# Last batch's experts in a decoder layer: windows of 64 sorted rows in place of 128, and the buffers they use

## The chip, the core and the metric

The kernel runs on one NeuronCore of a Trainium2 chip. The metric is the device time of one execution in microseconds. In texts and rows, PE is TensorE, DVE is VectorE, ACT is ScalarE, POOL is GpSimd and SP is SyncE. "PEld" are TensorE's weight loads, "PEldq" is TensorE's sequencer: register operations, register loads and waits.

## What is computed

A pre-norm decoder layer on `x` of 4 batches by 256 tokens by 256 channels: causal attention with 16 heads and top-4 chunk selection, a cross-attention-like product, and a mixture of 32 masked experts with top-1 routing. The change touches the experts alone:

```python
logits = einsum('bsd,ed->bse', layernorm(x), router_w)
top1_w, top1_idx = max(softmax(logits)), argmax(softmax(logits))
w_q = clip(round(weight / 0.5), -1, 1) * scale[:, None]
for e in range(32):                       # expert_masks: 32 x 256 x 256
    y = einsum('bsi,oi->bso', x, w_q * expert_masks[e])
    out = where(top1_idx == e, y * top1_w, out)
x = x + out
```

Each token needs one expert's 256x256 weights. The kernel sorts tokens by expert, so that each expert's tokens stand together.

## The kernel before

**Two groups.** Tokens of the batches 0 to 2 (six tiles of 128 sorted rows, `NA` = 6) are the first group. Each of its 37 segments (`SEGS`: 5 tile borders and 32 experts) takes one tile of 128 sorted rows, masked by DVE (`stage`), as the weights of four matmuls (two halves of the precision, `part`, by two halves of the channels, `kc`) over the expert's 256 output columns, and adds into the sums `sums_flat` (PSUM banks 0 to 2) at an address taken from a register (`multiply`, L1366). Tokens of the last batch (256 rows) are the second group. There the roles are swapped (`last_segment`, L1421): the expert's 128x128 block is the weight, and the moving operand is a window of 128 sorted rows of `last_x`, 256 columns wide because the high and the low half of each value stand side by side (`x`). A segment is four matmuls: two halves `o` of the output channels by two `kc`.

**Sliding windows.** Rows are sorted, so an expert's window begins at its first row and is written over all that the window covers; later experts write over what is theirs, since they come later. A window may not cross the middle of the 256 rows, where a PSUM bank ends: an expert that begins ahead of it and ends behind it is multiplied twice, once as the "edge" segment at a fixed place (`4 * P`), ahead of the loop over experts. The data have gaps of zero columns (POOL clears `last_x` at the start, L328) to run over. `HALVES` gives banks 4 and 5 to `o` = 0, banks 6 and 7 to `o` = 1.

**Order at the end.** PE's program for the last phase is written out by hand. 17 of the first group's segments (`MULTIPLIED_AT`) are done while the last batch's attention output is added, normalised, routed and sorted. Then L1399 multiplies by the permutation `perm` (8 matmuls, into `last_bank` 3 and 4); DVE makes the tables of starts `last_i` (L1050 to L1055), PE loads them into registers (`load_last`, L1406: the edge's expert, then 16 starts, and the other 16 at `e` = 16), ACT and DVE copy the permuted rows into `last_x` (L581, L274). From there PE takes the edge segment, and then for each expert its last-batch segment and two of the 20 first-group segments that are left (`2 if e < 12 else 1`); these run out at `e` = 9. The 22 experts left run alone.

**Behind the segments.** When the first group's last segment is done, DVE weighs and adds each of its six tiles (`finish`, L1003 and L587) and POOL scatters each to the output (L427). When the last batch's last segment is done (`half_done`), DVE adds the high and low columns (L1071, four reductions), PE transposes the results back (L1438, into `last_bank`), DVE finishes the two tiles, and POOL scatters them.

Of the kernel before, what the change touches and what calls it, by code (L numbers as in the profile page):

```python
# [48 lines left out]
def program(nc, x, ctxT, smask, kmask, wq, wk, wv, wo, xw, ffw, ffscale, masks, tables, consts, causal, out, scratch):  # L49
# [15 lines left out]
    with ExitStack() as ctx:  # L65
# [46 lines left out]
        last_x = sb("last_x", [P, KC, 4 * S], fp16)  # L112
# [21 lines left out]
        last_i = sb("last_i", [P, E_N + 1], i32)  # L134
# [47 lines left out]
        last_start, last_edge, last_place = small[:, 432:464], small[:, 464:465], small[:, 496:498]  # L182
# [3 lines left out]
        banks = pb("banks", [P, 8, 512])  # L186
        proj = banks[:, 0:2]
        sc = banks[:, 2:6]
        ot = banks[:, 6]
        y_flat = banks[:, 7]  # L190
        y = y_flat.rearrange("p (t n) -> p t n", t=TT)

        sums_flat = banks[:, :, :].rearrange("p b n -> p (b n)")[:, 0:NA * H]
        sort_bank = (0, 1, 3)
        last_bank = (3, 4)
# [74 lines left out]
        def copy_last_x(copy, kc, done):  # L270

            src = banks[:, last_bank[kc], :].rearrange("p (x t n) -> p t n x", x=2, t=TT)
            dst = last_x[:, kc, :].rearrange("p (t n x) -> p t n x", t=TT, x=2)[:, :, 0:P, :]
            copy(dst, src).then_inc(done, 1)  # L274
# [36 lines left out]
        def _(pool):  # L311
# [16 lines left out]
            nc.gpsimd.memset(last_x[:, :, :].rearrange("p k n -> p (k n)"), 0.0).then_inc(lb["cleared"], 1)  # L328
# [256 lines left out]
        def _(dve):  # L585
# [364 lines left out]
            def sort_tables():  # L950
# [9 lines left out]
                nc.vector.tensor_scalar(seg_i[:, 0, :], tile_f, float(H), None, ALU.mult)  # L960
# [48 lines left out]
            last_run, last_rank, last_low = early[:, 2384:2448], early[:, 2448:2512], early[:, 2512:2544]  # L1009
# [41 lines left out]
            lc.count(nc.vector.tensor_scalar(last_start[:, 1:E_N], last_ends[:, 0:E_N - 1], float(P), 2.0 * P, ALU.is_ge, ALU.mult))  # L1051
            lc(nc.vector.tensor_scalar(last_low, last_ends, float(P), None, ALU.is_le))
            lc.count(nc.vector.tensor_reduce(last_edge, last_low, AX.X, ALU.add))
            lc(nc.vector.scalar_tensor_tensor(last_i[:, 1:E_N], last_ends[:, 0:E_N - 1], 2.0, last_start[:, 1:E_N], ALU.mult, ALU.add))
            nc.vector.tensor_copy(last_i[:, E_N:E_N + 1], last_edge).then_inc(lb["tables"], 1)  # L1055
# [12 lines left out]
            for s_ in range(TT):  # L1068
                for o in range(2):
                    half = banks[:, HALVES[o] + s_, :].rearrange("p (n x) -> p n x", x=2)  # L1070
                    i = nc.vector.tensor_reduce(last_yT[:, o, s_, :], half[:, 0:P, :], AX.X, ALU.add)  # L1071
                i.then_inc(lb["yT"], 1)
            for t in range(TT):
                dve.wait_ge(lb["y_in_bank"], t + 1)
                finish(NA + t, banks[:, last_bank[t], 0:H])
# [3 lines left out]
        def _(pe):  # L1079
# [123 lines left out]
            def body(b, first, last):  # L1203
                for l in range(STEPS):
# [69 lines left out]
                    if last and l == AT_COLUMNS:  # L1274
                        sort_columns()
                        pe.wait_ge(tl["tables"], 1)
                        out_at.extend(load_seg(mybir.EngineType.PE, 0, 0, E_N, (NA - 1) * H))
# [78 lines left out]
            for m in range(3):  # L1356
# [3 lines left out]
            def multiply(j):  # L1360
# [3 lines left out]
                for part in range(2):  # L1364
                    for kc in range(KC):
                        i = mm(sums_flat[:, (j + 1) * H:(j + 2) * H] if e < 0 else sums_flat[:, bass.ds(out_at[e], H)], staged(j)[:, part, kc, :],  # L1366
# [43 lines left out]
            edge = load_last(E_N, E_N + 1, E_N - 1)[0]  # L1410
            starts = load_last(0, 16, 6 * P)
# [4 lines left out]
            def last_segment(at, weights, mark):  # L1416

                for o in range(2):
                    to = banks[:, HALVES[o]:HALVES[o] + 2, :].rearrange("p b n -> p (b n)")
                    for kc in range(KC):  # L1420
                        i = mm(window(to, at), weights(kc, o), window(last_x[:, kc, :], at), start=(kc == 0), stop=(kc == KC - 1), skip_group_check=True)  # L1421
# [76 lines left out]
```

## Time and profile before

| | us |
|---|---|
| median of 3 runs | 343.77 (342.18 to 345.11) |
| profiled execution, its own time | 343.11 |
| its span, first to last instruction | 341.1 |
| last phase, first matmul behind the register loads to end of span | 308.28 to 341.1 |

The page says what share of the span each engine was busy: PE 89%, PE's weight loads 78%, DVE 68%, ACT 66%, POOL 55%. A matmul's duration holds its way through the array, so that many of them in a row overlap and are worth less than their durations: 88 matmuls of 272 ns each stand in 9.8 us. The slices of the page show where in the 341 us the engines stand still, and "PEclk" the clock granted to TensorE in tenths of 2.4 GHz (9 is 90% or more). The chain of waits, which is followed back from the last instruction, shows which work set the end.

### The profile page before, as it was taken

The page shows a single profiled execution, that of the slowest core. Times are in us where ns is not written, and L with a number is a line of the kernel's source. Part 1 is how long each engine was busy: PE and PEld are TensorE (multiplying, and loading weights), DVE is VectorE, ACT ScalarE, POOL GpSimd, SP SyncE. Part 2 cuts the span into 40 slices and gives each one's busy share as a digit, 9 for nine tenths or more (in the row PEclk, how much of TensorE's full clock was granted, in tenths as well). Part 3 has the DMA queues.
Part 4 walks back from the last instruction along what each step waited for, and adds up shares of the span by engine and source line. Part 5 has one row for each costly group of instructions (what it writes and reads, how often), then busy time and mean ns, then how long its engine had stood idle before and what let it go on. Part 6 is the DMA issues. An engine that isn't in the chain of part 4 may idle for free.

```text
span 341.1 us, 7210 instructions
## 1 busy us (share of the span) xinstructions
PE 304.7 (89%) x2184; PEld 265.9 (78%) x2184; DVE 232.6 (68%) x874; ACT 226.8 (66%) x618; POOL 189.2 (55%) x196
## 2 busy tenths in 40 slices
PE   8898899999999989999998999999599986568991
PEld 3576788888889979898888889889598876447880
DVE  3577667855557778758667875768959739898242
ACT  2778899797867887886888698867568664220000
POOL 6476575776647766645687567554535880112062
PEclk9999999999999999999999999999699999999997
DMA  7995024336000000000000000000001120001020
GB/s 237 358 395 104 2 34 91 64 62 126 0 2 0 3 1 2 1 0 0 0 0 0 0 0 2 0 3 2 0 2 48 54 92 0 3 0 57 10 92 31
DMA packets 6252, 16.01 MB, mean 47 GB/s; under 512 B 784, under 2 KB 3024, under 8 KB 6224
## 3 DMA queue, kind: packets, MB, share of 16 engines
q0 software_dynamic: 2192, 7.28, 9.1%
q1 hardware_dynamic: 3728, 7.90, 6.6%
q10 hardware_dynamic: 304, 0.49, 0.5%
q8 instruction: 14, 0.23, 0.3%
q14 instruction: 14, 0.11, 0.1%
HBM read 17.73 MB, written 2.13 MB: 58 GB/s over the span
## 4 chain that ended last, share of the span: by engine, by line
PE 50%; DVE 18%; ACT 14%; issue 10%; POOL 2%; DMA 2%; DVEq 1%; SPq 0%; ACTq 0%; POOLq 0%
PE banks L1180 8%; PE banks L1145 8%; PE banks L1162 6%; PE banks L1421 4%; ACT pp L495 4%; PE banks L1181 3%; PE banks L1151 3%; PE banks L1191 3%; PE banks L1160 3%; PE banks L1366 3%; PE banks L1171 3%; ACT qs L451 3%; DMA experts<-in_wq_dram 2%; ACT oT_hi L444 2%; PE banks L1138 2%
## 5 line engine op out<-in xcount | busy, mean ns | idle before, releaser
L322 POOL TENSOR_TENSOR qs<-qs,tab_sb 128x512 f32<-128x512 f32 (+1 forms) x48 | 54.0, 1125 | 43.5 <-ACT qs L451 43.5
L1180 PE MATMUL banks<-pp,values 128*128 128x256 f32 x128 | 41.1, 403 | 7.0 <-ACT pp L495 5.6
L325 POOL TENSOR_TENSOR qs<-qs 128x512 f32<-128x512 f32 x32 | 41.6, 1300 | 10.4 <-DVE qs L587 6.5
L450 ACT ACTIVATE qs<-banks 64x512 f32<-64x512 f32 (+1 forms) x48 | 25.1, 524 | 28.2 <-PE banks L1145 24.7
L1162 PE MATMUL banks<-kt,qs 128*128 128x264 f32 x128 | 42.5, 414 | 0.0
L1191 PE MATMUL banks<-w_hi,oT_hi 128*128 128x256 f32 x128 | 38.9, 304 | 4.0 <-DVE oT_lo L587 4.0
L382 POOL TENSOR_TENSOR experts<-experts,tern_h 128x512 f16<-128x512 f16 (+1 forms) x32 | 38.8, 1217 | 1.8 <-DVE tern_h L699 1.8
L1191 PE MATMUL banks<-w_lo,oT_hi 128*128 128x256 f32 x128 | 36.1, 282 | 0.0
L1191 PE MATMUL banks<-w_hi,oT_lo 128*128 128x256 f32 x128 | 36.0, 281 | 0.0
L587 DVE TENSOR_TENSOR oT_lo<-banks,oT_hi 128x512 fp32r<-128x512 f32 x32 | 22.1, 691 | 15.3 <-ACT oT_hi L444 15.2
L521 ACT ACTIVATE pp<-pp,small 128x256 f32<-128x256 f32 x64 | 32.2, 503 | 0.0
L502 ACT ACTIVATE pp<-banks,small 128x128 f32<-128x128 f32 x64 | 23.5, 368 | 12.4 <-DVE small L724 12.2
L504 ACT ACTIVATE pp<-banks,small 128x256 f32<-128x256 f32 x64 | 30.6, 479 | 0.0
L724 DVE CUSTOM_DVE_ANT_1 banks<-banks,small 128x256 f32<-128x256 f32 x64 | 26.1, 449 | 5.8 <-DVE small L720 5.8
L729 DVE RECIPROCAL small<-small 128x4 f32<-128x4 f32 x32 | 5.7, 177 | 33.8 <-ACT pp L504 33.8
L1180 PEld LDWEIGHTS banks<-pp,values 128*128 128x128 f32 x128 | 19.6, 193 | 11.6 <-ACT pp L495 8.4
L1145 PE MATMUL banks<-xnT_hi,w_hi 128*128 128x256 f32 x128 | 27.0, 293 | 1.5 <-issue 0.8
L1160 PE MATMUL banks<-kt,qs 128*128 128x128 f32 x128 | 26.8, 291 | 1.7 <-issue 1.6
L1171 PE MATMUL banks<-con_all,pp 128*128 128x128 f32 x192 | 26.5, 274 | 2.0 <-ACT pp L521 1.9
L1191 PEld LDWEIGHTS banks<-w_hi,oT_hi 128*128 128x128 f32 x128 | 24.6, 193 | 4.3 <-issue 2.7
L495 ACT ACTIVATE pp<-banks 128x768 f32<-128x768 f32 x31 | 25.2, 813 | 4.1 <-PE banks L1171 3.5
L1181 PEld LDWEIGHTS banks<-pp,values 128*128 128x128 f32 x128 | 24.6, 192 | 3.4
(224 smaller groups left out, 866.8 us busy)
## 6 DMA issues: line engine op xcount, KB each, us to landing
experts<-in_masks_dram POOLq DMA_DIRECT2D x8, 512.0 KB, 6.9
experts<-in_wq_dram SPq DMA_DIRECT2D x4, 512.0 KB, 13.8
xscore<-scratch_rows SPq DMA_DIRECT2D x4, 264.0 KB, 3.4
experts<-in_wo_dram SPq DMA_DIRECT2D x2, 512.0 KB, 13.4
spill<-in_wo_dram SPq DMA_DIRECT2D x2, 512.0 KB, 13.0
rows<-in_x_dram SPq DMA_DIRECT2D x1, 768.0 KB, 14.8
experts<-in_wk_dram SPq DMA_DIRECT2D x1, 512.0 KB, 4.5
tab_sb<-in_tables_dram SPq DMA_DIRECT2D x1, 512.0 KB, 8.8
```

Of the source, the lines that this page charges most:

```text
L322: nc.gpsimd.tensor_tensor(sw, sw, (sin_sb if width == 1 else sinq_sb)[:, :].unsqueeze(1).to_broadcast([P, width, S]), ALU.mult).then_inc(s ...
L325: nc.gpsimd.tensor_tensor(dst, dst, sw, ALU.add).then_inc(rotation_done, 1)
L382: nc.gpsimd.tensor_tensor(e_ap, e_ap, tern_h[:, :], ALU.mult).then_inc(experts_ready, 1)
L495: nc.scalar.activation(pT[:, :, :], sc[:, 2 * qq:2 * qq + 2, 0:384], ACT.Copy).then_inc(probsT_ready, 1)
L521: last_i = nc.scalar.activation(probs[:, h, P:384], probs[:, h, P:384], ACT.Copy, scale=rsum[q][:, 2 + h:3 + h])
L1145: i = mm(proj[:, bk, h * S:(h + 1) * S], w(f"Q{g}", a)[:, kc * 512 + hh * D:kc * 512 + (hh + 1) * D], (xnT_hi if c == 0 else xnT_lo)[:, kc ...
L1160: mm(bk[:, 0:P], qt[:, q, h, 0:P], kt[:, g % 2, 0:P], start=True, stop=False)
L1162: mm(bk[:, P:P + S + NCH], qt[:, q, h, P:S], kt[:, g % 2, :], start=True, stop=False)
L1171: i = nc.tensor.transpose(sc[:, 2 * q + h, n * P:(n + 1) * P], probs[:, h, n * P:(n + 1) * P], id_sb[:, :])
L1180: mm(ot[:, h * S:(h + 1) * S], values[:, 0, g * D:(g + 1) * D], pT[:, h, 0:S], start=True, stop=False)
L1181: i = mm(ot[:, h * S + P:(h + 1) * S], values[:, 1, g * D:(g + 1) * D], pT[:, h, S:384], start=False, stop=True)
L1191: i = mm(y[:, t, :], (oT_hi, oT_lo)[a][:, h, t * P:(t + 1) * P], w(f"O{l // 2}", c)[:, hh * H:(hh + 1) * H], start=(l == 0 and h == 0 and ...
```

## The change

The last batch's segments take windows of 64 sorted rows (`WIN`), 128 columns of moving operand, in place of 128 rows. There are then four parts (`PARTS_LAST`) that a window may not cross, three edges in place of one, and the tables of starts and edges need more steps on DVE. `last_x` becomes one tensor for each `kc`, and PSUM is declared as two tensors: `banks` (0 to 5) and `wide` (6 and 7). The first group's sums move to banks 3 to 5 (`SUMS`), its last transposes (`sort_bank`) to bank 2, the permuted rows to banks 0 and 1, `o` = 0 of the segments to banks 0 and 1 and `o` = 1 to 6 and 7, and the transposes back to banks 2 and 3 (`out_bank`). A first-group segment follows each of the three edges; two follow each of the experts 0 to 5, one each of the experts 6 to 10. The starts are loaded as 16, then 8 at `e` = 8 and 8 at `e` = 10.

```diff
+WIN = 64
+PARTS_LAST = S // WIN
-HALVES = (4, 6)
+SUMS = 3
...
-        last_x = sb("last_x", [P, KC, 4 * S], fp16)
+        last_x = [sb(f"last_x{k}", [P, 4 * S], fp16) for k in range(KC)]
...
-        banks = pb("banks", [P, 8, 512])
+        banks = pb("banks", [P, 6, 512])
+        wide = pb("wide", [P, 2, 512])
...
-        sort_bank = (0, 1, 3)
-        last_bank = (3, 4)
+        sort_bank = (0, 1, 2)
+        last_bank = (0, 1)
+        out_bank = (2, 3)
+        halves_of = (banks[:, 0:TT, :], wide[:, :, :])
...
-            edge = load_last(E_N, E_N + 1, E_N - 1)[0]
-            starts = load_last(0, 16, 6 * P)
+            edges = load_last(E_N, E_N + PARTS_LAST - 1, E_N - 1)
+            starts = list(load_last(0, 16, 8 * P - 2 * WIN))
...
-                        i = mm(window(to, at), weights(kc, o), window(last_x[:, kc, :], at), start=(kc == 0), stop=(kc == KC - 1), skip_group_check=True)
+                        i = mm(window(to, at), weights(kc, o), window(last_x[kc][:, :], at), start=(kc == 0), stop=(kc == KC - 1), skip_group_check=True)
...
-                return flat[:, at:at + 2 * P] if isinstance(at, int) else flat[:, bass.ds(at, 2 * P)]
-
-            last_segment(4 * P, lambda kc, o: experts[:, bass.ds(edge, 1), kc, o * P:(o + 1) * P].rearrange("p a n -> p (a n)"), False)
+                return flat[:, at:at + 2 * WIN] if isinstance(at, int) else flat[:, bass.ds(at, 2 * WIN)]
+
+            for c in range(1, PARTS_LAST):
+                last_segment(4 * WIN * c, lambda kc, o: experts[:, bass.ds(edges[c - 1], 1), kc, o * P:(o + 1) * P].rearrange("p a n -> p (a n)"), False)
+                multiplies(done[0] + 1)
             for e in range(E_N):
-                if e == 16:
-                    starts = load_last(e, e + 16, 6 * P)
-                last_segment(starts[e % 16], lambda kc, o: experts[:, e, kc, o * P:(o + 1) * P], e == E_N - 1)
-                multiplies(done[0] + (2 if e < 12 else 1))
+                if e in (8, 10):
+                    starts = starts + list(load_last(len(starts), len(starts) + 8, 8 * P - 2 * WIN))
+                last_segment(starts[e], lambda kc, o: experts[:, e, kc, o * P:(o + 1) * P], e == E_N - 1)
+                multiplies(done[0] + (2 if e < 6 else 1))
```

```order
L1421 ISA
L1421 MATMUL banks<-last_x,experts 128x256
L1421 ISA
L1421 MATMUL banks<-last_x,experts 128x256
L1421 ISA
L1421 MATMUL banks<-last_x,experts 128x256 x2
L1438 MATMUL banks<-con_all,last_yT 128x128 x4
```

The same place now; rows are printed with the buffer numbers.

```order
L1434 ISA
L1434 MATMUL banks<-last_x0,experts 128x128
L1434 REGISTER_ALU
L1434 MATMUL banks<-last_x1,experts 128x128
L1434 REGISTER_ALU
L1434 MATMUL wide<-last_x0,experts 128x128
L1434 MATMUL wide<-last_x1,experts 128x128
L1453 MATMUL banks<-con_all,last_yT 128x128 x4
```

Four matmuls of half the columns stand there, and two of the three ISA have become single REGISTER_ALU; the first ISA makes four values, before it made five.

DVE's program between `perm` and the copy of the permuted rows (L274), before: L1050 to L1055 make the tables.

```order
L1049 TENSOR_SCALAR perm<-ffn_sb,small 128x256 x2
L1050 MEMSET last_i 128x1
L1051 TENSOR_SCALAR small<-early 128x31
L1052 TENSOR_SCALAR early<-early 128x32
L1053 TENSOR_REDUCE small<-early 128x1
L1054 SCALAR_TENSOR_TENSOR last_i<-early,small 128x31
L1055 CAST last_i<-small 128x1
```

The same place now.

```order
L1058 MEMSET last_i 128x1
L1060 SCALAR_TENSOR_TENSOR early<-early,con_all 128x96
L1062 TENSOR_SCALAR small<-early 128x31
L1063 TENSOR_REDUCE small<-early 128x3
L1065 SCALAR_TENSOR_TENSOR small<-early,small 128x31 x2
L1066 CAST last_i<-small 128x3
L1067 SCALAR_TENSOR_TENSOR small<-small,early 128x31
L1068 TENSOR_SCALAR last_i<-small 128x31
L819 TENSOR_SCALAR small<-small 128x2
```

Behind the memset, eight operations make the tables where five did; the last of them, on which PE's register loads wait, now depends on the one ahead of it.

## Rows read from the trace of the kernel before

**Rows 1.** The page: PE busy and clock granted, in 40 slices.
```profile
PE   8898899999999989999998999999599986568991
...
PEclk9999999999999999999999999999699999999997
```

**Rows 2.** Chain that ended last, from 305 us: start us, us, what.
```profile
308.28 0.61 PE banks L1366 x4
308.89 0.87 PE banks L1421 x8
309.76 0.87 PE banks L1366 x8
...
322.43 9.63 PE banks L1421 x88
...
332.07 1.42 DVE last_yT L1071 x4
...
334.62 0.96 POOL out_dram L427
...
335.88 0.96 POOL out_dram L427
```

**Rows 3.** PE sequencer's register operations of one window each, ns min/median/max.
```profile
L1421 PEldq FUSED_REGOPS  x48: 46/46/69, 324.1 to 330.6; - x48
...
L1421 PEldq FUSED_REGOPS  x47: 46/51/74, 308.4 to 322.2; - x47
...
L1366 PEldq FUSED_REGOPS  x21: 37/42/42, 308.2 to 319.9; - x21
...
L245 PEldq ALU_OP  x40: 32/32/42, 82.5 to 205.0; - x40
```

**Rows 4.** Register loads on the PE sequencer, by line.
```profile
L1406 PEldq TENSOR_LOAD <-last_i x3: 312/1107/1111, 306.7 to 323.0; - x3
...
L262 PEldq TENSOR_LOAD <-seg_i x2: 612/1467/2322, 271.7 to 274.1; - x2
```

**Rows 5.** PE in order of time, two places with shorter matmuls.
```profile
275.68 0.22 PE L1163 MATMUL banks<-ct_bf,id_bf 128*128 128x128 bf16 x1
275.74 0.33 PE L1160 MATMUL banks<-kt,qs 128*128 128x128 f32 x1
...
303.76 0.20 PE L1390 MATMUL banks<-last_oh,ct_bf 128*128 128x64 bf16 x1 [1.80 <-DVE last_oh L587]
303.80 0.19 PE L1391 MATMUL banks<-last_oh,ct_bf 128*128 128x64 bf16 x1
303.85 0.50 PE L1366 MATMUL banks<-experts,pp 128*128 128x256 f16 x3
```

**Rows 6.** Weight loads of the last batch's segments, ns min/median/max.
```profile
L1421 PEld LDWEIGHTS banks<-last_x,experts x132: 95/98/98, 308.6 to 331.7; 128*128 128x128 f16 x128, 128*128 x4
```

**Rows 7.** DVE ahead of the segments, in order of time.
```profile
305.85 0.18 DVE L1051 TENSOR_SCALAR small<-early 128x31 f32<-128x31 f32 x1
...
306.24 0.18 DVE L1054 SCALAR_TENSOR_TENSOR last_i<-early,small 128x31 int32<-128x31 f32 x1
306.46 0.15 DVE L1055 CAST last_i<-small 128x1 int32<-128x1 f32 x1
...
307.06 0.69 DVE L274 CAST last_x<-banks 128x512 f16<-128x512 f32 x1
```

**Rows 8.** POOL out of the last phase, in order of time.
```profile
324.21 0.95 POOL L427 DMA_INDIRECT out_dram<-xscore,tok_u  x1 [14.27 <-DVE xscore L587]
...
330.53 0.96 POOL L427 DMA_INDIRECT out_dram<-xscore,tok_u  x1 [0.30 <-issue]
```

**Rows 9.** Windows of 2 us: PE busy, PEld, DVE, ACT, POOL, PEclk, DMA.
```profile
242.00:244.00 2.00, 0.54 (x2) 0.57 (x3) 1.85 (x9) 0.11 (x1) 1.10 (x3) 0.52 0.00 0
...
302.00:304.00 2.00, 0.23 (x4) 0.23 (x5) 1.71 (x14) 0.53 (x3) 0.00 (x0) 1.00 0.00 0
...
306.00:308.00 2.00, 1.03 (x8) 0.67 (x8) 1.86 (x10) 0.60 (x1) 0.62 (x1) 1.00 0.00 0
```

More of the change, by code:

```diff
@@ L270, in copy_last_x @@
         def copy_last_x(copy, kc, done):
-            src = banks[:, last_bank[kc], :].rearrange("p (x t n) -> p t n x", x=2, t=TT)
-            dst = last_x[:, kc, :].rearrange("p (t n x) -> p t n x", t=TT, x=2)[:, :, 0:P, :]
+            src = banks[:, last_bank[kc], :].rearrange("p (x c n) -> p c n x", x=2, c=PARTS_LAST)
+            dst = last_x[kc][:, :].rearrange("p (c n x) -> p c n x", c=PARTS_LAST, x=2)[:, :, 0:WIN, :]
             copy(dst, src).then_inc(done, 1)
@@ L327, in _ @@
             pool.dma_start(ct_f, causal).then_inc(causal_loaded, 16)
-            nc.gpsimd.memset(last_x[:, :, :].rearrange("p k n -> p (k n)"), 0.0).then_inc(lb["cleared"], 1)
+            for k in range(KC):
+                i = nc.gpsimd.memset(last_x[k][:, :], 0.0)
+            i.then_inc(lb["cleared"], 1)
             pool.wait_ge(consts_loaded, 16)
@@ L1050, in _ @@
             nc.vector.memset(last_i[:, 0:1], 0)
[L1051 to L1052 removed]
+            starts_f, parts_f = last_ends[:, 0:E_N - 1], last_start[:, 1:E_N]
+            lc.count(nc.vector.scalar_tensor_tensor(last_low, last_ends.unsqueeze(1).to_broadcast([P, PARTS_LAST - 1, E_N]), float(P // WIN),
+                                                    bound[:, 0:PARTS_LAST - 1].unsqueeze(2).to_broadcast([P, PARTS_LAST - 1, E_N]), ALU.mult, ALU.is_le))
+            lc(nc.vector.tensor_scalar(parts_f, starts_f, float(WIN), None, ALU.is_ge))
             lc.count(nc.vector.tensor_reduce(last_edge, last_low, AX.X, ALU.add))
[L1054 to L1055 removed]
+            for c in range(2, PARTS_LAST):
+                lc(nc.vector.scalar_tensor_tensor(parts_f, starts_f, float(c * WIN), parts_f, ALU.is_ge, ALU.add))
+            nc.vector.tensor_copy(last_i[:, E_N:E_N + PARTS_LAST - 1], last_edge)
+            lc(nc.vector.scalar_tensor_tensor(parts_f, parts_f, float(WIN), starts_f, ALU.mult, ALU.add))
+            nc.vector.tensor_scalar(last_i[:, 1:E_N], parts_f, 2.0, None, ALU.mult).then_inc(lb["tables"], 1)
             top_weight(LAST)
@@ L1069, in _ @@
                 for o in range(2):
-                    half = banks[:, HALVES[o] + s_, :].rearrange("p (n x) -> p n x", x=2)
-                    i = nc.vector.tensor_reduce(last_yT[:, o, s_, :], half[:, 0:P, :], AX.X, ALU.add)
+                    half = halves_of[o][:, s_, :].rearrange("p (c n x) -> p c n x", c=PARTS_LAST // TT, x=2)
+                    i = nc.vector.tensor_reduce(last_yT[:, o, s_, :].rearrange("p (c n) -> p c n", c=PARTS_LAST // TT), half[:, :, 0:WIN, :], AX.X, ALU.add)
                 i.then_inc(lb["yT"], 1)
@@ L1074, in _ @@
                 dve.wait_ge(lb["y_in_bank"], t + 1)
-                finish(NA + t, banks[:, last_bank[t], 0:H])
+                finish(NA + t, banks[:, out_bank[t], 0:H])
         @block.tensor
@@ L1355, in _ @@
             pe.wait_ge(tl["sortedT"], 2)
-            for m in range(3):
+            for m in range(SUMS, SUMS + 3):
                 mm(banks[:, m, :], id_bf[:, :], zeros_bf[:, :], start=True, stop=False, skip_group_check=True)
@@ L1365, in multiply @@
                     for kc in range(KC):
-                        i = mm(sums_flat[:, (j + 1) * H:(j + 2) * H] if e < 0 else sums_flat[:, bass.ds(out_at[e], H)], staged(j)[:, part, kc, :],
+                        i = mm(sums_flat[:, (j + 1) * H:(j + 2) * H] if e < 0 else all_flat[:, bass.ds(out_at[e], H)], staged(j)[:, part, kc, :],
                                experts[:, bass.ds(extra_e[j], 1), kc, :].rearrange("p a n -> p (a n)") if e < 0 else experts[:, e, kc, :],
```

21 lines of the change are left out of this document (11 added, 10 removed).

## Prediction

> **What bounds the kernel now.** I read the page's slices first: TensorE is busy 80 to 99% of nearly every one, falls to 56% around 290 to 310 us, goes back to 89 to 99% in the last phase, and the last slices are the tail [rows 1]. Then the chain of waits from 305 us on. The reader is to see that from 308.28 to 332 us it is PE matmuls alone: four of L1366 first, then blocks of 8 and 4, in which a segment of four matmuls costs 0.87 / 2 = 0.44 us whichever group it belongs to (8 in 0.87, L1421 or L1366), and at last 88 matmuls of L1421 in 9.63 us, 0.109 us each [rows 2]. Behind them the chain goes through DVE's reductions (332.07) to POOL's two last scatters (334.62, 335.88). So the last phase is bound by the pace of PE's matmuls, and a shorter segment counts in full until something else holds PE back. The candidate is PE's own sequencer, which makes the addresses: 48 of its register operations (16 segments of three) start between 324.1 and 330.6 us, so 6.5 / 47 = 0.137 us from one to the next. They take 46, 46 and 69 ns, 54 on average, which leaves about 0.084 us between one's end and the next one's start, for the dispatch and the matmuls between [rows 3]. Three of them make 0.41 us a segment: just under the matmuls' 0.436.
>
> **The change, part by part.**
>
> *Start of the phase: later by 0.80 us.* DVE's five table operations run from 305.85 to 306.61 (306.46 + 0.15), 0.152 us each [rows 7]. Now there are eight. At the same mean they cost 0.46 us more; if each waited for the one before it, as L1055 at 306.46 waits for L1054 at 306.24 (0.22), 8 x 0.22 = 1.76, 1.0 more. Walking through the new order, where five of the eight hand-overs are dependent and two operations have 96 elements for 32, I get 1.41 us: +0.65. Then the register load of the edges: one value takes 312 ns and 16 take 1,107 (L1406), 5 take 612 and 32 take 2,322 (L262) [rows 4]. Between 1 and 5 values that is 75 ns a value, so three edges cost 0.46, +0.15. PE's matmuls begin right behind these loads, and the DVE work behind the tables moves by the same 0.65: the copy at 307.06 ends at 308.40 in place of 307.75, still ahead of the loads' end, so it costs nothing more.
>
> *Segments beside the first group: -1.66 us.* Before, the edge and the experts 0 to 9 (11 segments) stand among 20 of the first group's: 31 x 0.436 = 13.52 us. Now 3 + 11 = 14 short ones stand among the same 20. The pace of a 128-column matmul with its weight load isn't in the trace for fp16, but its neighbours are: a bf16 one of 128 columns (L1163) starts at 275.68 and the next matmul at 275.74, to two digits 0.06, where half of 0.109 is 0.055; and two of 64 columns start 0.04 and 0.05 apart, each with its own weight load [rows 5]. I take 0.056: 14 x 4 x 0.056 = 3.14, with 8.72 for the first group 11.86. Here the sequencer keeps up: an expert with one first-group segment costs it 0.37 (next step) + 0.126 (42 ns and the 0.084 gap, L1366 in [rows 3]) = 0.50 against 0.66 of matmuls. Bounds for the matmul: 0.056 and today's 0.109.
>
> *Experts alone: -2.2 us.* Before, 22 x 0.436 = 9.60. Now 21 remain, 0.224 us of matmuls each, but the sequencer needs one fused operation of four values (between 46 ns for three and 69 for five: 57) and two single ones (32 ns, L245 in [rows 3]), and three gaps: 57 + 64 + 3 x 84 = 0.37 us. So **the sequencer is the bound here**, and only 0.066 of the 0.212 us per segment is won: 21 x 0.37 = 7.8 us. From that comes off what the sequencer is ahead. It had issued 47 operations by 322.2 (4 for the edge, three for each expert: it stood at expert 14), whose matmuls run at 322.26 + 4 x 0.436 = 324.0: ahead by 1.8 us, 17 matmuls [rows 2, 3]. 17 to 18 matmuls of the new mixture (4 x 0.056 + 4 x 0.109, mean 0.083) are 1.5 us. Two loads of eight values, at e = 8 and 10, cost about 0.75 us each, between 0.61 for five and 1.11 for 16 [rows 4], with 0.06 each for the dispatch 1.62, and the experts 8, 9 and 10 take 3 x 0.50 of the sequencer against 3 x 0.66 of matmuls: it loses 1.1 of the 1.5 and is about 0.4 ahead when the experts are alone. 7.8 - 0.4 = 7.4, against 9.6: -2.2. Bounds: loads as short as 0.31 or as long as 1.11 each move it by -0.9 and +0.7; gaps after the single operations of 0.06 in place of 0.084 give -0.9.
>
> *Behind the segments: nothing.* DVE's reductions read as many elements, the transposes and the finishing are the same, and the new banks sit behind waits that stand there anyway (the permuted rows wait for `perm`, the transposes back for the reductions). The clearing of `last_x` as two halves is at the start, POOL's work of no other size. POOL could take a gain away: six scatters begin at 324.21 and the sixth ends at 331.49 [rows 8]; with 0.30 to the next it is free at 331.8. They hang on the first group's end, which moves by +0.80 - 1.66 = -0.86, so POOL is free at 330.9. The seventh is asked for at 334.62 - 3.06 = 331.6: still later, so POOL hides nothing yet, but it caps the whole gain at 334.6 - 330.9 = 3.7 us.
>
> **Sum:** +0.80 - 1.66 - 2.2 = -3.06 us, 343.11 to 340.05 for the profiled execution. The median of the runs is 0.66 above that execution: 343.77 - 3.06 = **340.7**.
>
> At one place a page speaks against the change. The Trainium skill, page "TensorE: Matmul & The Clock Gate", section "Back-to-back issue gap", gives for a stream of weight loads and matmuls about 81 ns per matmul at 128 columns, and 56 only without the loads. By it the mixed stretch would be 14 x 4 x 0.081 + 8.72 = 13.3 us, a gain of 0.3 there, while the experts alone stay bound by the sequencer: an estimate of 341.7 in all. The rows of this trace lean to 56, but hold no stretch of such matmuls.
>
> **Rivals.**
> 1. *The weight load sets the pace of the short matmuls.* A load of these weights is busy 98 ns [rows 6]; at 256 columns it hides under 109. For it speaks that number alone; against it the 0.056, 0.04 and 0.05 of [rows 5]. At 0.098 a matmul: mixed 5.5 + 8.7 = 14.2 (+0.7), alone 21 x 0.392 = 8.2 (-1.4), with the start +0.8: +0.1, 343.9, no change. Near 0.08, halfway, the mixed stretch gains 0.3, the sequencer gets 0.8 ahead in place of 0.4 (7.0, -2.6), in sum -2.1 and 341.7. This one ends **on the other side**: were 128 columns no faster than 256 (0.109), mixed +1.3, alone 21 x 0.436 = 9.16 (-0.4), start +0.8: +1.7, 345.4, slower. It decides from 0.097 us a matmul on.
> 2. *The clock falls.* PE's pause ahead of the phase grows by 0.8 us, behind a thin stretch. In 242 to 244 us, with PE busy 0.54, the granted clock was 0.52, that is 1.2 GHz for nearly all of it; yet in 302 to 304 PE was busy 0.23 and in 306 to 308 1.03, and the clock stayed at 1.00, 2.4 GHz [rows 9]. The spell seen at the lower level makes one slice of 8.5 us a 6 (0.6 to 0.7) [rows 1]: 5 to 7 us at half. The same spell at the start of the phase would cost 2.5 to 3.5 us of matmuls: 343.2 to 344.2.
> 3. *More than that is won, and POOL's scatters become the bound.* If the gaps behind single operations are 0.06, or the loads of eight are short, the reductions come 3.9 us earlier and POOL caps it: -3.7, 340.1.
> 4. *The change gives nothing, since the sequencer was the bound already.* Against it: it was 1.8 us ahead at 322.2, and after its load of 1.1 us the matmuls did not pause (88 in 9.63 us).
>
> **How the numbers follow.** My forecast has 0.62 (its own range 339.8 to 341.5, with the bounds of DVE's tables, the loads and the gaps), rival 1 0.16 (0.05 of it slower than before at all), rival 2 0.08, rival 3 0.13, rival 4 0.01. The runs before lie 2.9 us apart, so a median of a few is uncertain by about 1 us; I let the range run from 339.3, a bit below POOL's cap, to 343.0, and leave out most of rival 1's slow end and rival 2. About 1% (3.4 us) is what a measurement of this kernel can tell from no change. The forecast itself is 0.9%, just within it: a third of its chance and most of rival 3 fall over the line, 0.35 for faster; slower by over 1% needs the clock to fall and a slow pace together, 0.04; 0.61 for within 1%.
>
> **What would show it.** In the changed kernel's trace: the first segment behind the loads at about 309.1 us; a weight-load pace of 0.056 us in the last batch's blocks of four among the first group's; the first group's last matmul at 321.3; from there segments at 0.37 us, with idle time on PE put down to its sequencer, and the last matmul near 328.7; the single register operations at 32 ns with about 0.08 between; POOL's seventh scatter at 331.5 with about 0.6 us of idle ahead of it. The forecast is wrong if the short matmuls stand 0.08 or more apart, if the experts alone run at 0.3 us or less, if the seventh scatter follows the sixth at once, or if the clock drops behind 309 us.

## The result, and the profile after

| | before | after |
|---|---|---|
| median of the runs, us | 345.21 (341.83 to 349.03, 12 runs) | 342.02 (339.0 to 347.44, 12 runs) |
| profiled execution, us | 343.11 | 342.43 |
| its span, us | 341.1 | 340.5 |

The ratio of after to before is 0.9939, 95% interval 0.9912 to 0.9966: the change makes the kernel 0.3 to 0.9% faster, inside the 1% that was called no change, and less than the 0.9% of the forecast (340.7 / 343.77 = 0.9911). The ratio is taken from the faster executions of each kernel alone; the medians in the table, of all twelve, lie further apart (0.991). The time itself lies in the range and 1.3 us above the forecast; but the forecast was counted from 343.77 us, and before's median was 345.21 this time, so the ratio is what to hold against it. It stands for about -2.1 us (0.0061 of 344) where the sum had -3.06. Two later comparisons gave 0.9993 and 0.994 (e1 and e13 below). Both kernels' runs scatter more than the three runs of before had shown, so the comparison of two profiles needs care: they can differ in where TensorE's clock was low.

The slices of the page, for the changed kernel, show that first.

```profile
PE   7898899999999989999998999999599986567991
...
PEclk9999999999999999999999999999789999997996
```

Around 240 to 255 us stand a 7 and an 8, where [rows 1] has one 6. New is the 7 in slice 37, 306 to 315 us: before had a 9 there. The windows of 2 us in which it lies (PE busy, PEld, DVE, ACT, POOL, PEclk, DMA):

```profile
308.00:310.00 2.00, 0.17 (x2) 0.17 (x3) 2.00 (x6) 0.00 (x0) 1.24 (x2) 1.00 0.00 0
310.00:312.00 2.00, 2.00 (x19) 1.73 (x18) 2.00 (x7) 0.00 (x0) 0.95 (x1) 0.76 0.37 135
312.00:314.00 2.00, 2.00 (x16) 1.61 (x14) 2.00 (x7) 0.00 (x0) 0.00 (x0) 0.50 0.26 53
314.00:316.00 2.00, 2.00 (x21) 1.73 (x20) 1.65 (x6) 0.00 (x0) 0.00 (x0) 0.89 0.28 90
316.00:318.00 2.00, 2.00 (x25) 1.84 (x23) 0.00 (x0) 0.00 (x0) 0.00 (x0) 1.00 0.00 0
```

The granted clock is 0.50, that is 1.2 GHz, for 3.4 us beginning at 311.0. In 312 to 314 PE starts 16 matmuls, in 316 to 318 it starts 25. The chain of waits from 304 us on has it piece by piece (start, duration, what):

```profile
305.69 0.62 DVE perm L1057 x2
...
309.83 0.61 PE banks L1379 x4
...
311.62 0.85 PE banks L1379 x4
...
316.57 0.87 PE banks L1379 x8
...
323.60 0.44 PE banks L1379 x4
...
328.84 0.19 PE banks L1434 x2
329.20 0.19 PE banks L1434 x2
...
331.45 1.42 DVE last_yT L1084 x4
...
333.99 0.96 POOL out_dram L435
...
335.26 0.96 POOL out_dram L435
```

Four first-group matmuls take 0.85 us at 311.62; eight take 0.87 at 316.57, as in [rows 2]. From 323.6 on the experts are alone: `banks` halves (`o` = 0) begin 0.36 us apart (328.84, 329.20), the pace of PE's sequencer. Its operations in that stretch (ns minimum/median/maximum):

```profile
L1434 PEldq ALU_OP  x39: 32/32/32, 323.8 to 330.9; - x39
L1434 PEldq FUSED_REGOPS  x20: 55/55/60, 323.7 to 330.8; - x20
```

In 7.1 us 20 fused and 39 single operations start, three a segment, against three fused ones of 46, 46 and 69 in [rows 3]. POOL's seventh scatter begins after 0.89 us of idle time (in brackets), where the sixth and the eighth begin after the usual 0.30:

```profile
332.15 0.96 POOL L435 DMA_INDIRECT out_dram<-xscore,tok_u  x1 [0.30 <-issue]
333.99 0.96 POOL L435 DMA_INDIRECT out_dram<-xscore,tok_u  x1 [0.89 <-DVE xscore L595]
335.26 0.96 POOL L435 DMA_INDIRECT out_dram<-xscore,tok_u  x1 [0.30 <-issue]
```

**The phase by stages.** All later kernels are compared in this table. The zero is the start of the first `perm` operation on DVE, the last point that all of them share; "first" is the start of the first matmul behind the register loads (it belongs to a first-group segment), "mixed" the time from there to the start of the first group's last matmul, "alone" from there to the start of the last batch's last matmul, "end" the end of the span. "First" and "end" are counted from zero. "Low clock" are the stretches of 1.2 GHz that overlap zero to the last expert matmul, by start (from zero) and length. The names of the runs are those of the experiments below.

| kernel | perm at | first | mixed | alone | end | low clock |
|---|---|---|---|---|---|---|
| before | 305.31 | 2.98 | 13.87 | 9.61 | 35.83 | none |
| after | 305.69 | 4.14 | 13.94 | 7.43 | 34.83 | 5.4, 3.4 |
| e1, e13: after again | 304.21, 305.46 | 4.14, 4.14 | 12.29, 13.94 | 7.40, 7.43 | 33.15, 34.82 | none; 5.4, 3.4 |
| e2, e14: after, idle matmuls | 305.65, 304.30 | 4.15, 5.27 | 12.39, 12.19 | 7.60, 7.61 | 33.45, 34.38 | none; 0.5, 3.4 |
| e3: before, idle matmuls | 304.16 | 4.27 | 13.87 | 9.61 | 37.11 | 0.6, 3.4 |
| e4: before once more | 305.88 | 2.98 | 15.43 | 9.61 | 37.37 | 2.8, 3.4 |
| e5: fixed addresses | 304.82 | 4.15 | 12.39 | 4.75 | 32.75 | none |
| e6: narrow windows, old buffers | 305.97 | 4.15 | 12.41 | 8.20 | 34.07 | none |
| e8, e15: first load of four | 303.89, 305.12 | 3.71, 3.70 | 12.28, 12.36 | 7.41, 7.56 | 32.72, 32.93 | none |
| e9: new buffers alone | 303.97 | 3.06 | 17.18 | 8.30 | 37.92 | 0.4, 6.8 |
| e10: loads recut, idle matmuls | 304.31 | 4.54 | 12.19 | 6.63 | 33.13 | 0.3, 3.4 |
| e11: loads recut | 310.52 | 3.20 | 12.28 | 6.53 | 31.77 | none |
| e12: before, longer pause | 305.91 | 4.77 | 16.21 | 9.62 | 39.96 | 2.8, 6.8 |

The two profiles' difference in this table: +1.16 first, +0.07 mixed, -2.18 alone, -0.05 behind, in sum -1.00; `perm` is 0.38 later, so that the spans differ by -0.6 (341.1 to 340.5).

### The profile page after: what moved, and what is told of

The parts are those of the page before. It is cut to its first block, busy times and chain, and to the rows that moved or that the text cites. A ratio compares the mean times of both kernels' runs of the same rounds, so it can differ in the third digit from the quotient of the medians.

```text
span 340.5 us, 7238 instructions
## 1 busy us (share of the span) xinstructions
PE 301.6 (89%) x2191; PEld 263.6 (77%) x2192; DVE 233.7 (69%) x877; ACT 226.8 (67%) x618; POOL 189.1 (56%) x197
## 4 chain that ended last, share of the span: by engine, by line
PE 53%; DVE 17%; ACT 14%; issue 10%; DMA 2%; POOL 1%; DVEq 1%; SPq 0%; ACTq 0%
PE banks L1158 9%; PE wide L1193 9%; PE banks L1175 6%; ACT pp L503 4%; PE wide L1204 4%; PE wide L1194 4%; PE banks L1164 3%; PE banks L1173 3%; PE banks L1379 3%; PE banks L1184 3%; ACT qs L459 3%; DMA experts<-in_wq_dram 2%; ACT oT_hi L452 2%; PE banks L1151 2%; PE banks L1434 2%
## 5 line engine op out<-in xcount | busy, mean ns | idle before, releaser
L1193 PE MATMUL wide<-pp,values 128*128 128x256 f32 x128 | 41.4, 406 | 7.0 <-ACT pp L503 5.6
L1204 PE MATMUL wide<-w_hi,oT_hi 128*128 128x256 f32 x128 | 38.9, 304 | 4.0 <-DVE oT_lo L595 4.0
L1204 PE MATMUL wide<-w_lo,oT_hi 128*128 128x256 f32 x128 | 36.1, 282 | 0.0
L1204 PE MATMUL wide<-w_hi,oT_lo 128*128 128x256 f32 x128 | 36.0, 281 | 0.0
L595 DVE TENSOR_TENSOR oT_lo<-wide,oT_hi 128x512 fp32r<-128x512 f32 x32 | 22.1, 691 | 15.6 <-ACT oT_hi L452 15.5
L1193 PEld LDWEIGHTS wide<-pp,values 128*128 128x128 f32 x128 | 19.8, 194 | 11.6 <-ACT pp L503 8.4
L1204 PEld LDWEIGHTS wide<-w_hi,oT_hi 128*128 128x128 f32 x128 | 24.7, 193 | 4.4 <-issue 2.7
L1194 PEld LDWEIGHTS wide<-pp,values 128*128 128x128 f32 x128 | 24.7, 193 | 3.5
```

The costliest lines, as they stand in the source:

```text
L1193: mm(ot[:, h * S:(h + 1) * S], values[:, 0, g * D:(g + 1) * D], pT[:, h, 0:S], start=True, stop=False)
L1194: i = mm(ot[:, h * S + P:(h + 1) * S], values[:, 1, g * D:(g + 1) * D], pT[:, h, S:384], start=False, stop=True)
L1204: i = mm(y[:, t, :], (oT_hi, oT_lo)[a][:, h, t * P:(t + 1) * P], w(f"O{l // 2}", c)[:, hh * H:(hh + 1) * H], start=(l == 0 and h == 0 and ...
```

## The experiments

### Is it the changed kernel that loses the mixed stretch, or that execution?

e1 is the changed kernel again, without an edit. e2 puts ten idle matmuls into the pause ahead of the tables' wait, e3 five of them into before.

```diff
+            for _ in range(10):
+                mm(banks[:, 2, :], id_bf[:, :], zeros_bf[:, :], start=True, stop=True)
             pe.wait_ge(lb["tables"], 1)
```

> The changed kernel itself, as the reference of the three beside it. Theory (the pause ahead of the last phase, grown by 1.2 us, lets TensorE's clock fall to 1.2 GHz for 3.4 us behind it, which takes back some 1.7 us): a spell at about 0.5 of the clock again between 310 and 316 us, ratio to before 0.992 to 0.996. Rival (the spell was chance and the missing gain is something else in the mixed stretch): no spell, and the same ratio.

> Ten matmuls of 512 columns on zeros into a free bank (bank 2) stand in the pause between the permuted rows and the first segment; nothing else differs. Clock theory: the granted clock stays at 1.00 from 305 us to the end of the segments, the 31 to 34 segments up to the first group's end take 12.3 us in place of 14.3, the first group ends 1.7 to 2 us earlier, and the ratio to before falls to 0.987 to 0.991 (another 1 to 1.7 us off, the rest taken by the sequencer, which has less lead). Rival: the clock makes no difference to the end, ratio as e1.

> The same for the kernel before: five such matmuls in its shorter pause (into bank 5). Clock theory: its clock stood at 1.00 there, so nothing is won: ratio 0.998 to 1.002. Rival (dummy matmuls help whatever the clock did): as much as e2 against e1.

Measured, against before on the same chip (342.93 us median): e1 343.45 us, ratio 0.9993 (0.9965 to 1.0021); e2 340.61, 0.9929 (0.9903 to 0.9956); e3 343.42, 1.0006 (0.9982 to 1.003). e1's profiled execution was the fastest of its twelve, 339.26 us, and ran without a stretch of 1.2 GHz in the phase, behind a pause of the same length (first 4.14). PE stood still from 306 to 308 us there, and the clock stayed at 1.00:

```profile
306.00:308.00 2.00, 0.00 (x0) 0.00 (x0) 1.90 (x8) 0.13 (x1) 1.03 (x1) 1.00 0.00 0
308.00:310.00 2.00, 1.65 (x19) 1.50 (x20) 2.00 (x7) 0.00 (x0) 1.17 (x2) 1.00 0.18 68
310.00:312.00 2.00, 2.00 (x25) 1.84 (x23) 2.00 (x7) 0.00 (x0) 0.00 (x0) 1.00 0.23 78
312.00:314.00 2.00, 2.00 (x25) 1.84 (x23) 2.00 (x6) 0.00 (x0) 0.00 (x0) 1.00 0.49 133
```

25 matmuls start in two microseconds where the profile of after had 19 and 16, and the mixed stretch is 12.29 us for 13.94: the 3.4 us at 1.2 GHz cost 1.65, half of their length. This pair, before and e1, is the one to read the change from; neither has low clock in the phase: +1.16 first, -1.58 mixed, -2.21 alone, -0.05 behind, **-2.68 us**. In e3's profile the low clock lay on the idle matmuls themselves, so that the first segment waited for them: 4.27 in place of 2.98. For e1 neither forecast held in full: its profile had no low stretch in the phase, as the rival had it, but with it the mixed stretch came back too, so the missing gain was the clock's; and its ratio lies above 0.992 to 0.996. e2's ratio missed the 0.987 to 0.991 of the clock theory, and its profile shows no more than e1's (mixed 12.39 and 12.29); that the idle matmuls help rests on the medians alone. e3 came out as forecast, nothing won.

### Does a longer pause bring the low clock about?

e4 was meant to lengthen before's pause by repeating the load of the edge three times; the values of the repeated loads aren't used, and the trace has one load of the edge as before, so it is **before once more**. e12 does it truly, with the starts in three loads.

```diff
-            starts = load_last(0, 16, 6 * P)
+            starts = [r for a, b in ((0, 3), (3, 8), (8, 16)) for r in load_last(a, b, 6 * P)]
```

> The kernel before with three more register loads of one value in the pause, 0.37 us each: the pause grows by 1.1 us and nothing else. Clock theory: the clock falls behind it in the last phase too, so it costs 1.1 + 1.7 to 3.4 us, ratio 1.008 to 1.013. Rival (pause alone): 1.1 us, 1.003.

> The kernel before with its sixteen starts loaded into TensorE's registers by three loads (3, 5 and 8 values) instead of one; nothing else changes. By the durations seen (0.79, 0.61 and 0.59 us instead of 1.11) the first segment comes 3.9 to 4.1 us behind the first perm operation instead of 2.98: about the pause of the changed kernel in front of before's segments. Theory P, the pause alone: before's time plus 1.0 us, ratio 1.003. Theory C, the longer pause also makes the clock fall to 1.2 GHz in the last phase more often, which cost 1.6 us where it was seen: up to plus 2.6 us, ratio 1.006 to 1.008, and a lower mean clock than before's in most executions. Theory N: the scatter of the clock hides both, ratio within 0.998 to 1.002.

e4 measured 344.39 us, ratio 1.0016 (0.9986 to 1.0046), no difference, and tests neither of its forecasts. Its profile has a use all the same: before, with its short pause, had 3.4 us of 1.2 GHz in the last phase too (mixed 15.43 for 13.87, 1.56 us). The low clock there is not a thing of the changed kernel alone.

e12 measured 346.63 us against 343.44, ratio 1.0081 (1.0047 to 1.0114), so +1.6 to +3.9 us. The load of five values took 1.41 us, not the 0.61 that I had expected from [rows 4], and the pause grew by 1.79. The row of its five loads (minimum/median/maximum) has the one value, the three and the five:

```profile
L1406 PEldq TENSOR_LOAD <-last_i x5: 315/778/1405, 307.3 to 327.7; - x5
```

The chain of e12 starts the phase at 1.2 GHz:

```profile
310.67 1.03 PE banks L1366 x4
311.71 1.71 PE banks L1421 x8
313.41 1.71 PE banks L1366 x8
315.12 0.69 PE banks L1421 x4
315.81 0.87 PE banks L1366 x8
```

Eight matmuls take 1.71 us up to 315, then 0.87. That stretch began at 308.7 us, where e4's began as well, and lasted 6.8 us where e4's lasted 3.4. In e12 5 of 12 executions had a mean granted clock of 0.967 or less, 2 of 17 of before on that chip had 0.968 or less. The ratio's middle is 1.0 us above the pause alone, but its interval takes in the pause alone. That a longer pause calls for more low clock is likely by this and not shown.

### The same question on the changed kernel

e13 is the changed kernel a third time, e14 the one with idle matmuls a second time, e8 and e15 load four values in the first register load in place of three (a fourth column of `last_i` is set to zero for it), which shortens the pause by 0.43 us.

```diff
-            edges = load_last(E_N, E_N + PARTS_LAST - 1, E_N - 1)
+            edges = load_last(E_N, E_N + 4, E_N - 1)
```

> The changed kernel once more, beside the next two. Without a stretch of 1.2 GHz in the last phase it is 2.7 us below before (ratio 0.992); with one in half of the executions, 1.9 (0.9945); with one in nearly all, about 1 (0.997). Earlier comparisons gave 0.9939 and 0.9993.

> The changed kernel with ten idle matmuls in the pause in front of the segments. Theory C, the pause brings the low clock about: 1.5 to 3 us below the changed kernel of this comparison, as before (340.61 against 343.45 us), and a higher mean clock in most executions. Theory S, scatter between comparisons: the two agree within 0.7 us.

> The changed kernel, but the edges are loaded as four values (the fourth a zero) in place of three. In the changed kernel that load took 0.79 us, where one of one value took 0.31, one of five 0.61 and one of eight 0.59. If the time goes by the number of pieces of a power of two, four values take about 0.35 to 0.45 us and the first segment comes 0.35 to 0.45 earlier, at 3.7 to 3.8 us behind the start of perm in place of 4.14. Rival (it goes by where the values stand): 0.8 again.

> The changed kernel with four values in its first register load instead of three, which takes 0.34 instead of 0.79 us; its one profile showed the first segment 3.71 us behind the first permutation instead of 4.14, and the end 0.43 us earlier. Theory C: the shorter pause also leaves the clock high more often, 1 to 2.5 us below the changed kernel of this comparison. Theory S: 0.3 to 0.6 us below it.

Against 343.11 us of before: e13 340.92, ratio 0.994 (0.9909 to 0.9971); e14 340.55, 0.9906 (0.9877 to 0.9935); e15 341.24, 0.995 (0.9911 to 0.9989); e8's single time was 338.52. The load of four values took 342 ns, that of three 787 (the changed kernel's row first, then e8's):

```profile
L1419 PEldq TENSOR_LOAD <-last_i x1: 787/787/787, 307.7 to 307.7; - x1
```

```profile
L1420 PEldq TENSOR_LOAD <-last_i x1: 342/342/342, 305.9 to 305.9; - x1
```

Medians say little here, since the executions come in groups. For the changed kernel (35 executions in three comparisons) the spans are 337.1 to 337.4 us twice, 338.5 to 339.0 eleven times, 339.8 to 340.5 eleven times, 341.5 to 342.2 eight times and 344.0 to 345.5 three times, at a mean clock of 0.99, 0.97, 0.976 to 0.977, 0.966 to 0.967 and 0.957 to 0.96. The third group's profiles (after and e13) agree to 0.01 us in every stage: 3.4 us of 1.2 GHz at 311.0 and 310.9. No profile fell into the second group or the last two, so where those had their low clock isn't known.

From 339.8 us up lie 22 of the 35; with idle matmuls 2 of 21 (e2, e14). By that count idle matmuls go with fewer long executions. By the medians they help in one comparison (2.8 us, e1 and e2); in the other (e13 and e14) they are 0.4 us apart with overlapping intervals, within theory S's 0.7, and theory C's 1.5 to 3 us was missed.

With four values in the load, a pause 0.43 us shorter, 6 of 12 lie from 339.8 - 0.43 us up, about the share of the changed kernel. e15's median is 0.3 us above e13's, so both its forecasts were missed, C's and S's: the 0.43 us that e8's and e15's traces show don't show in the median.

The traces say what goes ahead of a low stretch. Every one in the 16 profiles, up to the last matmul of the experts, begins inside a pause of PE of over 1 us or at most 1.4 us behind its end (in after the pause runs from 307.41 to 309.83 and the clock falls at 311.0). But not every pause is followed by one: PE stands still for 2.5 us at about 241 us in all 16, and the clock falls there in 14. What decides between them stays open.

### What bounds the experts alone

e5 gives the last 21 experts a fixed window instead of one from registers, e6 keeps the narrow windows and puts `last_x` and PSUM back as they were, e9 takes the new buffers with the old windows of 128 rows (e7, its first version, gave no time). e5 leaves out the places of these experts' rows, so that its result for the last batch isn't the reference's and only its time is of use.

```diff
-                last_segment(starts[e], lambda kc, o: experts[:, e, kc, o * P:(o + 1) * P], e == E_N - 1)
+                last_segment(starts[e] if e < 11 else 0, lambda kc, o: experts[:, e, kc, o * P:(o + 1) * P], e == E_N - 1)
```

```diff
-        last_x = [sb(f"last_x{k}", [P, 4 * S], fp16) for k in range(KC)]
+        last_x = sb("last_x", [P, KC, 4 * S], fp16)
...
-        banks = pb("banks", [P, 6, 512])
-        wide = pb("wide", [P, 2, 512])
+        banks = pb("banks", [P, 8, 512])
+        wide = banks[:, 6:8]
```

```diff
-WIN = 64
+WIN = 128
```

> The kernel of e2, but the experts 11 to 31 of the last batch read and write a window at a fixed place in place of the one from their register (so the last batch's result is not the reference's): the same matmuls, without address operations on the sequencer. Sequencer theory: the stretch of experts alone falls from 7.4 us to 21 x 0.224 = 4.7, the reductions come 2.7 us earlier, and then POOL's scatters hold the end: the seventh follows the sixth at once, 26.2 us behind the start of perm in place of 26.9, so only 0.7 us reach the end. Rival (the matmuls with their weight loads set the pace of that stretch): it stays at 7.4.

> The kernel of e2 with the windows of 64 rows, but with last_x and PSUM as one tensor each, as before the change: three fused register operations per segment in place of one and two single ones. Sequencer theory: 0.41 us a segment in the stretch of experts alone in place of 0.37, so about 0.9 us more there, 8.2 to 8.5 us. Rival: as e2, 7.4 to 7.6.

> The kernel before with the new places of the last batch's buffers alone (one row tile for each k, one run of sums for each o, so that an address takes one fused step instead of several), and each expert's segment still 128 rows, 256 columns a matmul. What I take to be shown so far: in the stretch where both groups' segments alternate and in the one where the last batch's stand alone, before's matmuls of 256 columns (0.107 us each, four a segment, 0.43 us) cover the sequencer's address steps. Theory A, TensorE itself sets the pace at 256 columns: fewer address steps bring nothing, the stretch from the first expert segment to the last stays 23.4 to 23.8 us (before: 23.48), of which alone about 9.6. Rival B, before's sequencer was already partly the bound: the stretch with the last batch alone shrinks by 0.5 us or more, to at most 9.1, and the kernel's whole gain does not need the narrower segments. Against the run with the narrow segments and the old buffers (8.20 alone) and the whole change (7.40 to 7.60), A says: narrowing gives 1.4, placing gives 0.6 to 0.8 but only on top of narrowing.

e5 and e6 carry the ten idle matmuls and stand beside e2. e5 measured 339.63 us (4 runs, before 343.1), ratio 0.9864 (0.9778 to 0.9951). Its experts alone take 4.75 us, 2.85 less than e2's 7.60:

```profile
L1436 PE MATMUL banks<-last_x,experts x42: 219/219/219, 321.5 to 326.0; 128*128 128x128 f16 x42
L1436 PE MATMUL wide<-last_x,experts x42: 219/219/219, 321.6 to 326.1; 128*128 128x128 f16 x42
```

84 matmuls in 4.63 us, 0.056 each with a weight load each; no register operation stands between. The two loads of eight starts are gone with the addresses, since nothing reads them (its trace has two register loads in this phase, e2's has four); they could change how far the sequencer is ahead, but not the pace of all 21 segments. That pace is 0.223 us in e5 throughout; in e1 it is 0.223 for the first three, then mostly 0.358 and 0.373 on average. The sequencer is the bound of the experts alone. But the end came only 0.70 us earlier than in e2, and not 2.85, since POOL's scatters had become the last:

```profile
329.74 1.01 POOL L435 DMA_INDIRECT out_dram<-xscore,tok_u  x1 [0.30 <-issue]
331.06 0.96 POOL L435 DMA_INDIRECT out_dram<-xscore,tok_u  x1 [0.30 <-issue]
332.32 0.96 POOL L435 DMA_INDIRECT out_dram<-xscore,tok_u  x1 [0.30 <-issue]
```

The seventh (331.06) follows the sixth with the same 0.30 as all others: the cap of rival 3.

e6 (one time, 341.86 us) has 8.20 alone against e2's 7.60, as the sequencer theory had it. e9 (one time, 343.83) puts 76 matmuls of 256 columns into the stretch alone:

```profile
L1433 PE MATMUL banks<-last_x,experts x38: 270/272/274, 324.3 to 332.3; 128*128 x38
L1433 PE MATMUL wide<-last_x,experts x38: 270/272/273, 324.5 to 332.5; 128*128 x38
```

From 324.3 to 332.5, 8.19 us by 75 steps, 0.109, before's distance of [rows 2]. The stretch is shorter (8.30 for 9.61) because its order leaves 19 experts alone and not 22. The low clock covers the phase's first 4.1 us of matmuls (7.2 - 3.06); less half of that, an estimate, first to last matmul is 25.48 - 2.07 = 23.41 against before's 23.48. So theory A holds: cheaper addresses bring nothing at 256 columns. Of the experts alone, the narrow windows bring 1.4 of the 2.0 us between before and e2, and the placing the other 0.6. In the 1.4 is one segment less in the stretch (21 for 22, 0.44 us); from first to last matmul, where the order drops out, before has 23.48 us, e6 20.61 and e2 19.99, so 2.9 and 0.6.

### A version that beats both

e11 takes the load of four of e8, cuts the starts into loads of eight, one ahead and three among the segments, and e10 adds seven idle matmuls.

```diff
-            edges = load_last(E_N, E_N + PARTS_LAST - 1, E_N - 1)
-            starts = list(load_last(0, 16, 8 * P - 2 * WIN))
+            edges = load_last(E_N, E_N + 4, E_N - 1)
+            starts = list(load_last(0, 8, 8 * P - 2 * WIN))
...
-                if e in (8, 10):
+                if e in (3, 5, 7):
```

> The changed kernel with its register loads cut in another way (four values in the first load instead of three, since the load of four took 0.34 us and that of three 0.79; the starts eight at a time, the first eight ahead, the others among the segments) and seven idle matmuls that read nothing new ahead of the wait for the tables. Theory: the first segment comes 3.2 to 3.4 us behind the first perm operation instead of 4.14 (0.45 from the first load, 0.50 from the second), nothing is lost later as each further load of 0.59 stands where the matrix unit has queued work. Device time 0.8 to 0.9 us below the changed kernel with idle matmuls, so against before a ratio of about 0.985 to 0.990. Rival: the matmuls queued ahead don't cover the loads among the segments, 0.6 us is lost for each of three, and the time is no better than that of the changed kernel (0.993 to 0.996). Second rival: the idle matmuls do nothing and the ratio is that of the same kernel without them.

> As the run before it, without the seven idle matmuls: same cut of the loads. Theory that idle matmuls matter: more executions have a stretch of 1.2 GHz in the last phase, and the time is 1 to 2 us above the run with them. Theory that they don't: the two agree within 0.5 us, and what separated the changed kernel with and without them in an earlier comparison (340.6 against 343.5 us) was the executions' own scatter or the shorter rest of the chain.

Against 343.44 us of before: e10 339.12 us (6 runs), ratio 0.9868 (0.9829 to 0.9908); e11 339.21 (7 runs), 0.9866 (0.9825 to 0.9907). Both beat the changed kernel's 0.9939 and 0.994, though the changed kernel was not timed beside them, and agree with each other as the second theory of e11 said, so here the idle matmuls are worth nothing. e11's profile was of its slowest execution, which lost some 5 us ahead of this phase (`perm` at 310.52), but the phase itself ran without low clock: first 3.20, alone 6.53 where e1 had 7.40. The loads among the segments are 0.59 us each and cost nothing there, for mixed is 12.28 us as in e1; matmuls are queued ahead of them. The last load starts at 321.85 us, 4.2 us ahead of the first group's last matmul, where e1's starts 1.7 us ahead of it, and the sequencer has more lead when the experts are alone: eight segments at 0.223 us, where e1 has three. Its end is set by POOL again:

```profile
325.84 0.45 PE banks L1380 x4
326.31 0.49 DVE early L1011
326.83 0.43 DVE xscore L595
327.31 0.75 issue
328.06 0.95 POOL out_dram L435
...
335.64 1.10 POOL out_dram L435
336.74 0.30 issue
337.05 0.96 POOL out_dram L435
```

The chain goes from the first group's last segment straight into eight scatters in a row; the reductions behind the experts no longer stand in it.

## Why the prediction was right or wrong, point by point

The sum was -3.06 us, and the undisturbed pair of traces (before, e1) has -2.68; the two profiles on record have -1.00 in the phase, for the clock. Three steps failed: the price of the load of three values (0.787 us, not 0.46), the chance of 0.08 for the fall of the clock (the recorded profile has it, and it took 1.65 us back), and the 1% below which no change was to be told (the interval of the twelve runs excludes 1). The mechanism, narrower matmuls until the sequencer binds, was right.

- **Start +0.80: wrong by 0.36, the load.** DVE's tables were sized rightly: their last operation starts at 307.51 in the changed kernel and PE's first load, counted from `perm`, at +2.04 for +1.34, +0.70 for +0.65. The failed step is "Between 1 and 5 values that is 75 ns a value, so three edges cost 0.46": three values took 0.787. It put a line through two rows of [rows 4]. All the loads seen here, aligned ones of 1, 3, 4, 5, 8, 16 and 32 values in 0.31, 0.79, 0.34, 0.61, 0.59, 1.10 and 2.32 us and five values from the fourth on in 1.41, fit another reading: 0.26 to 0.34 us a piece, where a piece is a group of four in a load that starts at a multiple of four, and else a single value. That reading is worked out behind the runs; e8 shows the part that matters, 0.45 us less with a fourth value.
- **Mixed -1.66: right, -1.58 measured** where the clock stood. Short matmuls with weight loads stand 0.056 us apart (e5), so rival 1 with its 98 ns is out, and so is its end on the other side: weight loads that are busy 98 ns each don't set the pace. The Trainium skill, "TensorE: Matmul & The Clock Gate", section "Back-to-back issue gap", has about 81 ns for such pairs at 128 columns; the trace doesn't agree, by 84 matmuls at 56. That the estimate of 341.7 made by it lies nearer the measured 342.02 than the forecast does is luck: the mixed stretch gained 1.58 us and not the 0.3 that it gave.
- **Alone -2.2: right, -2.21.** The sequencer's bound of 0.37 a segment came out at 0.36 for most and 0.373 on average (single operations 32 ns, the fused one 55 for 57), and e5 shows it as the bound. Its lead is three segments at 0.223, so 3 x 0.15 = 0.45 us for the 0.4 forecast. There is luck in that: the loads of eight took 0.59 each and not the 0.75 taken, which alone would have put it 0.3 further ahead, and what took that back isn't shown.
- **Behind: nothing. Right** (-0.05). **The cap at POOL** is real, shown by e5 and e11; after has 0.89 us of idle time ahead of the seventh scatter, 0.59 more than the usual 0.30, with 0.6 forecast.
- **Rival 2, the clock falls, given 0.08: that was too little.** It is what the recorded profile shows, by name in the last line of the prediction's signs, and 1.65 us of what is missing against the sum. The price was worked out as for a stretch of 5 to 7 us; 3.4 us came, at half cost, so 342.4 and not 343.2 to 344.2. The step that failed was to read the chance of such a stretch from one profile of before, in which one lay at 242 us and none in the last phase. A second profile of the same kernel (e4) has one in the last phase as well: the low clock is not the changed kernel's alone. By an estimate the chance should have been nearer a half: 22 of 35 executions of the changed kernel have spans from 339.8 us up, and its two profiles with such a stretch lie among these; for the others it isn't shown where the clock was low.
- **The range and the class.** 342.02 lies in the range; faster by 0.6% is within the 1%. "Same" was the likeliest by a forecast of 0.9%, but the measured interval (0.9912 to 0.9966) shuts out a ratio of 1, so the kernel did get faster: three runs 2.9 us apart made me call 1% what can be told, and twelve a side tell 0.3%.

Against before, the ratios of the changed kernel in three comparisons were 0.9939, 0.9993 and 0.994. The middle one isn't explained: 6 of its 12 executions had a clock of 0.966 to 0.967, where the others had 1 each, and its interval (0.9965 to 1.0021) takes in no gain at all. So the -2.68 us are shown in the traces; how much of them an execution keeps depends on its clock.

## What to carry to other kernels

Where matmuls become shorter, size the sequencer's register operations and register loads first: they set the pace here, and cutting and placing the loads (four values rather than three, eight early rather than sixteen late) was worth 1.4 us on top of the change's 2.7 in traces without low clock in this phase. Don't price a resource by a line through two sizes when its cost may go in steps; take the size itself from a row or run it. And before a gain of under 1% is read from two profiles, compare where in each the clock was low: one stretch in the phase under study was worth more than half the gain.

## What the runs showed of the hardware that was not expected

- A register load of three values took 0.787 us and one of four 0.342; of five values beginning at the fourth 1.405, of eight 0.59.
- Stretches of 1.2 GHz lasted 3.4, 6.8 or 10.2 us ahead of the tail (after 311.0, before 242.1, e11 244.3), and most of each lay on matmuls that had started again behind a pause. They came at like places in different kernels: at 241.5 to 244.3 in 14 of the 16 profiles of the table and not in e1 and e8, near 295 in e2, e3, e4, e6, e9, e10, e12 and e14, where all 16 have a pause of 2.8 to 2.9 us (in e11 at 297.4). An execution without any until its tail (e1) was the fastest of its comparison.
- Idle matmuls in a pause don't keep it at 2.4 GHz with certainty: in e3, e10 and e14 the low clock lay on them and the first segment came 1.1 to 1.3 us later than it would have.
